# Splitting tile inputs before they are turned, and turning them by DMA instead of on TensorE

**Profile.** How to read it: one execution, slowest core, us unless ns; L and a number is a source line. 1 busy time by engine, 2 the same in 40 slices (tenths; PEclk the granted TensorE clock), 3 DMA queues, 4 the chain that set the end, 5 groups by cost and what they waited for, 6 DMA issues and landing times.

```text
span 1106.3 us, 25765 instructions
## 1 busy us (share of the span) xinstructions
PE 1047.9 (95%) x10103; PEld 711.9 (64%) x10103; DVE 946.3 (86%) x2121; ACT 578.9 (52%) x877; POOL 645.2 (58%) x758
## 2 busy tenths in 40 slices
PE   7877999999999999999999999999999999999575
PEld 6644666666666666666666666666666666666443
DVE  6988987788888998889888998889888898888685
ACT  3543544455555555555455555555555555556144
POOL 2235543456676666666676666666676656665446
PEclk9999999999999999999999999999999999999779
DMA  9324212222212222122312322223222323221200
GB/s 357 125 63 87 44 35 49 49 49 49 46 37 49 54 49 52 36 54 54 45 40 48 54 50 45 43 54 54 49 39 45 44 45 42 41 42 27 44 1 34
DMA packets 156119, 61.47 MB, mean 56 GB/s; under 512 B 137104, under 2 KB 153056, under 8 KB 155488
## 3 DMA queue, kind: packets, MB, share of 16 engines
q1 hardware_dynamic: 155840, 59.79, 25.5%
q10 hardware_dynamic: 160, 0.04, 0.0%
HBM read 22.06 MB, written 4.19 MB: 24 GB/s over the span
## 4 chain that ended last, share of the span: by engine, by line
PE 82%; DVE 9%; issue 2%; POOL 2%; ACT 1%; DMA 0%; POOLq 0%; SPq 0%; DVEq 0%
PE bank L912 28%; PE bank L994 14%; PE bank L959 14%; PE bank L977 7%; PE bank L945 7%; PE bank L1026 2%; PE bank L1097 2%; PE bank L1116 2%; PE bank L1076 1%; PE bank L1009 1%; PE bank L1109 1%; PE bank L1195 1%; DVE k_l L1951 1%; DVE v_l L1729 0%; DVE a_l L1969 0%
## 5 line engine op out<-in xcount | busy, mean ns | idle before, releaser
L1339 ACT ACTIVATE q_h<-bank,vecs 128x512 f16<-128x512 f32 x128 | 88.0, 687 | 180.0 <-PE bank L912 179.7
L1969 DVE SCALAR_TENSOR_TENSOR a_l<-bank,vecs,a_h 128x512 f16<-128x512 f32 x124 | 92.6, 747 | 64.8 <-ACT a_h L1371 64.8
L994 PE MATMUL bank<-wo_h,a_h 128*128 128x256 f16 x480 | 130.7, 272 | 3.3 <-issue 0.5
L994 PE MATMUL bank<-wo_h,a_l 128*128 128x256 f16 x480 | 130.8, 272 | 0.0
L994 PE MATMUL bank<-wo_l,a_h 128*128 128x256 f16 x480 | 130.7, 272 | 0.0
L1563 POOL TENSOR_TENSOR scores<-scores,row_max 128x512 f32<-128x512 f32 x63 | 65.8, 1044 | 98.8 <-DVE row_max L1945 98.8
L977 PE MATMUL bank<-p_T,v_h 128*128 128x128 f16 x1024 | 101.6, 222 | 11.9 <-issue 11.9
L1357 ACT ACTIVATE v_h<-bank 128x512 f16<-128x512 f32 x128 | 74.9, 585 | 72.3 <-PE bank L959 72.3
L977 PEld LDWEIGHTS bank<-p_T,v_h 128*128 128x128 f16 x1024 | 83.9, 99 | 34.9 <-issue 13.5
L1729 DVE TENSOR_TENSOR v_l<-bank,v_h 128x512 f16<-128x512 f32 x128 | 87.8, 686 | 21.4 <-ACT v_h L1357 21.0
L1359 ACT ACTIVATE k_h<-bank,vecs 128x512 f16<-128x512 f32 x128 | 87.4, 683 | 33.0 <-PE bank L912 32.7
(11 more groups left out here) (397 smaller groups left out, 3348.8 us busy)
## 6 DMA issues: line engine op xcount, KB each, us to landing
x_ring<-in_x_dram SPq DMA_DIRECT2D x32, 128.0 KB, 2.4
c_in<-in_ctx_dram SPq DMA_DIRECT2D x30, 128.0 KB, 2.1
out_dram<-y_out SPq DMA_DIRECT2D x27, 128.0 KB, 1.7
raw_k<-in_L_xattn_ki_w_dram SPq DMA_DIRECT2D x4, 512.0 KB, 6.0
raw_q<-in_L_xattn_q_w_dram SPq DMA_DIRECT2D x4, 512.0 KB, 10.1
raw_v<-in_L_xattn_vi_w_dram SPq DMA_DIRECT2D x1, 2048.0 KB, 18.1
x_ring<-in_L_xattn_nq_s_dram SPq DMA_DIRECT2D x1, 1024.0 KB, 9.6
ff_area<-in_L_xattn_nki_s_dram SPq DMA_DIRECT2D x1, 1024.0 KB, 11.6
```

Of the source, the lines that this page charges most:

```text
L994: mm = pe.matmul(bank_o[:, 0:DIM], a[:, quad % 2, h, s * P:(s + 1) * P], w[:, head * DIM:(head + 1) * DIM], start=h == 0 and i == 0, stop= ...
L1339: act.activation(q_h[:, j % 2, :, half], product_bank(j, "q")[:].rearrange("p (b t) -> p b t", t=SEQ), ACT.Identity, bias=vecs[:, j:j + 1] ...
L1969: dve.scalar_tensor_tensor(a_l[:, (u - 1) % 2, s, :], product_bank(j, "a")[:], value_bias(j), a_h[:, (u - 1) % 2, s, :], ALU.add, ALU.subt ...
```

**Starting point.**

| what | value |
|---|---|
| median of 3 runs | 1107.96 us (1107.81 to 1111.78) |
| the profiled execution's own time | 1108.2 us |
| its span in the trace | 1106.3 us |
| mean granted TensorE clock | 0.986 |
| TensorE matmul busy | 1047.9 us, 95% |
| VectorE busy | 946.3 us, 86% |
| GpSimd busy | 645.2 us, 58% |
| ScalarE busy | 578.9 us, 52% |
| chain that ended last, by engine | TensorE 82%, VectorE 9%, issue 2%, GpSimd 2%, ScalarE 1% |
| transposing DMAs, issue to landing | 3.2 us median, 128 of them |

**Computes.**

```python
x = x + attention(layernorm(x), ctx)         # ctx: 64 x 64 x 256
x = x + feed_forward(layernorm(x))

def attention(x, context):
    q = rms_norm(x @ q_w + q_b, nq_s)            # (64, 64, 16, 128)
    k = rms_norm(context @ ki_w + ki_b, nki_s)
    v = context @ vi_w + vi_b
    return softmax(q k^T / sqrt(128)) v @ o_w + o_b
```

**Modification.** In the main loop ScalarE rounds a block's fp32 inputs, laid side by side in one tile, to fp16 (split_h); GpSimd subtracts to get the low part (split_l); two DMAs then transpose the parts into the places that the products read. The four fp32 transposes on TensorE and VectorE's subtraction go away. The ScalarE operation moves to the front of its slot, the gram product and the DMAs' semaphores take over the waits, and a few operations of the first tile change slots. The first tile's own inputs, in the setup, are turned as before. The diff, cut to its core:

```diff
-        c_in = sb("c_in", [P, 2, DIM], F32)
-        xn = sb("xn", [P, 2, DIM], F32)
+        inputs = sb("inputs", [P, 2, 2 * DIM], F32)
+        xn, c_in = inputs[:, :, 0:DIM], inputs[:, :, DIM:2 * DIM]
...
+        split_h, split_l = (gy[:, i * DIM:(i + 1) * DIM].bitcast(F16) for i in range(2))
...
+        def turned_count(b):
+            return 16 * (b.value - BLOCKS + 1)
+
+        def gram_slot(turn, u):
+            return 2 if turn.first == 0 and u == 0 else QUAD * u + 1
+
+        def both_inputs(b, u):
+            return k["inputs"][:, u % 2, :]
...
 # sync
+                def turn_inputs(b, block_turn, u):
+                    if b.exists(n_blocks):
+                        if block_turn.first >= 2:
+                            sp.wait_ge(k_mm, HEADS * (block_turn.value - 1))
+                        for dst, src, ready, done in zip(inputs_of(block_turn.first), (split_h, split_l), (xc_hi, xc_lo), (xh_turned, xl_turned)):
+                            need(sp, ready, b, n_blocks)
+                            sp.dma_start_transpose(dst[:, u, :, :], src[:]).then_inc(done, 16)
+
                 def body(turn):
                     for u in range(BLOCKS):
+                        turn_inputs(*block_of(turn, u, 4))
                         turn_probs(at_tile(turn, 8, 2 * u - 1))
...
 # tensor
-                def turn_inputs(b, u, bank_p=bank_prep):
...
-                    for i in range(2 * KC):
-                        src = (norm, context)[i // KC](b, u)
-                        mm = pe.transpose(bank_p[:, i * P:(i + 1) * P], src[:, (i % KC) * P:(i % KC + 1) * P], ident[:])
-                    mm.then_inc(xc_mm, 1)
-
                 def gram_block(b, u, bank_p=bank_prep):
...
-                    need(pe, xc_lo, b, n_blocks)
                     if b.first < BLOCKS:
+                        need(pe, xc_lo, b, n_blocks)
                         pe.wait_ge(gram_lo, 2 * len(GRAM_PARTS))
+                    else:
+                        pe.wait_ge(xh_turned, turned_count(b))
+                        pe.wait_ge(xl_turned, turned_count(b))
...
-                        if s == 0 and late_slot(turn, j) != 0:
-                            turn_inputs(ahead, u)
                         if s == 0:
                             ff_up(fresh + -1, 0)
+                        if j == gram_slot(turn, u):
+                            gram_block(ahead, u)
                         if s == 1:
-                            gram_block(ahead, u)
                             ff_up(fresh + -1, 1)
...
 # scalar
+                        if s == 0 and late_slot(turn, j) != 0:
+                            inputs_high(block_of(turn, u, 4)[0], u)
...
-                        if s == 0 and late_slot(turn, j) != 0:
-                            inputs_high(turn, block_of(turn, u, 4)[0], u)
...
-                        need(act, xc_mm, b, n_blocks)
-                        act.activation(inputs_of(b.first // BLOCKS)[0][:, u, :, :].rearrange("p s t -> p (s t)"), bank_p[:],
-                                       ACT.Identity).then_inc(xc_hi, 1)
+                        need(act, xn_done, b, n_blocks)
+                        act.wait_ge(c_loaded[u], quarter_count(b, u))
+                        if b.first > BLOCKS:
+                            act.wait_ge(xh_turned, turned_count(b + -1))
+                            need(act, gy_step, b + -1, n_blocks, GY_STEPS, 3)
+                        else:
+                            act.wait_ge(gy_step, 3 * BLOCKS)
+                        act.activation(split_h[:], both_inputs(b, u), ACT.Identity).then_inc(xc_hi, 1)
...
 # gpsimd
+                def inputs_low(b, u):
+                    if b.exists(n_blocks):
+                        need(pool, xc_hi, b, n_blocks)
+                        if b.first > BLOCKS:
+                            pool.wait_ge(xl_turned, turned_count(b + -1))
+                        pool.tensor_tensor(split_l[:], both_inputs(b, u), split_h[:], ALU.subtract).then_inc(xc_lo, 1)
...
                             pool.tensor_tensor(by_batch(shifted), by_batch(scores), over_keys(row_max),
                                                ALU.subtract).then_inc(shift_done, 1)
+                        if late_slot(turn, j) == 1:
+                            inputs_low(Item(BLOCKS), 0)
+                        if s == 0 and late_slot(turn, j) != 0:
+                            inputs_low(ahead, u)
                         b = fresh + -2
                         if s == 0 and b.exists(n_blocks):
                             need(pool, gq_step, b, n_blocks, GQ_STEPS)
...
 # vector
-                def inputs_low(b, u, bank_p=bank_prep):
-                    if b.exists(n_blocks):
-                        need(dve, xc_hi, b, n_blocks)
-                        in_h, in_l = inputs_of(b.first // BLOCKS)
-                        low(in_l[:, u, :, :].rearrange("p s t -> p (s t)"), bank_p[:],
-                            in_h[:, u, :, :].rearrange("p s t -> p (s t)"), xc_lo)
...
-                        if s == 0 and late_slot(turn, j) != 0:
-                            inputs_low(ahead, u)
```

More of the change, by code:

```diff
@@ L633, in main @@
         ph_turned, pl_turned = sem("ph_turned"), sem("pl_turned")
+        xh_turned, xl_turned = sem("xh_turned"), sem("xl_turned")
         q_lo, k_lo, v_lo, av_lo, o_added = (sem(n) for n in ("q_lo", "k_lo", "v_lo", "av_lo", "o_added"))
@@ L753, in main @@
         d_work = (wq_h, wq_l, wk_h, wk_l, wv_h)
-        d_early, d_late = k["c_in"][:].rearrange("p u d -> p (u d)").bitcast(BF16), inputs_of(n_tiles)[1][:].rearrange("p u s t -> p (u s t)").bitcast(BF16)
+        d_early, d_late = k["inputs"][:, 0, :].bitcast(BF16), inputs_of(n_tiles)[1][:].rearrange("p u s t -> p (u s t)").bitcast(BF16)
         d_norms = inputs_of(n_tiles)[0][:].rearrange("p u s t -> p (u s t)").bitcast(F32)
@@ L783, in d_hn_of @@
         def d_hn_of(lo, hi):
-            return d_span(k["xn"][:, 0, :], d_norms, lo, hi)
+            return d_span(k["xn"][:, 1, :], d_norms, lo, hi)
         def d_hconst_of(i, lo, hi):
@@ L919, in q_project @@
                         if j == 0:
-                            need(pe, xc_lo, at_tile(turn, BLOCKS, BLOCKS - 1), n_blocks)
+                            if turn.first == 0:
+                                pe.wait_ge(xc_lo, BLOCKS)
+                            else:
+                                pe.wait_ge(xh_turned, turned_count(at_tile(turn, BLOCKS, BLOCKS - 1)))
+                                pe.wait_ge(xl_turned, turned_count(at_tile(turn, BLOCKS, BLOCKS - 1)))
                         project(product_bank(j, "q"), wq_h, wq_l, j, 0, turn.first).then_inc(q_mm, 1)
@@ L1016, in gram_block @@
                         return
-                    need(pe, xc_lo, b, n_blocks)
                     if b.first < BLOCKS:
+                        need(pe, xc_lo, b, n_blocks)
                         pe.wait_ge(gram_lo, 2 * len(GRAM_PARTS))
+                    else:
+                        pe.wait_ge(xh_turned, turned_count(b))
+                        pe.wait_ge(xl_turned, turned_count(b))
+                    if b.first > BLOCKS:
+                        need(pe, fs_done, b + -1, n_blocks)
                     if b.first == BLOCKS - 1:
@@ L1125, in body @@
                         q_project(turn, n, j)
-                        if late_slot(turn, j) == 1:
-                            turn_inputs(Item(BLOCKS), 0)
                         head_scores(n + -1, at_tile(turn, 8, (j - 1) // 2), (j - 1) % 2)
@@ L1340, in body @@
                                            ACT.Identity, bias=vecs[:, j:j + 1]).then_inc(q_hi, 1)
-                        if late_slot(turn, j) == 1:
-                            inputs_high(turn, Item(BLOCKS), 0)
+                        if s == 0 and late_slot(turn, j) != 0:
+                            inputs_high(block_of(turn, u, 4)[0], u)
                         b = fresh + -1
@@ L1357, in body @@
                             act.activation(v_h[:, u % 2, s, :], product_bank(j, "v")[:], ACT.Identity).then_inc(v_hi, 1)
+                            if late_slot(turn, j) == 1:
+                                inputs_high(Item(BLOCKS), 0)
                             need(act, k_mm, n, n_heads)
@@ L1458, in last_probs_high, with inputs_high @@
                     act.activation(by_half(probs_h), halves_of(probs), ACT.Identity).then_inc(probs_hi, 1)
-                def inputs_high(turn, b, u, bank_p=bank_prep):
+                def inputs_high(b, u):
                     if b.exists(n_blocks):
-                        need(act, xc_mm, b, n_blocks)
-                        act.activation(inputs_of(b.first // BLOCKS)[0][:, u, :, :].rearrange("p s t -> p (s t)"), bank_p[:],
-                                       ACT.Identity).then_inc(xc_hi, 1)
+                        need(act, xn_done, b, n_blocks)
[3 more added lines that the diff above has]
+                            need(act, gy_step, b + -1, n_blocks, GY_STEPS, 3)
+                        else:
```

(15 more changed lines are left out.)

**After the run.** The kernel now needs 2.0% more time.

| | before | changed |
|---|---|---|
| median | 1108.73 us (1107.81 to 1111.78, 4 runs) | 1132.14 us (1131.34 to 1133.05, 4 runs) |
| ratio, 95% interval | | 1.020 (1.0182 to 1.0217) |
| span of the profiled execution | 1106.3 us | 1130.9 us |
| TensorE busy | 1047.9 us, 95% | 1038.7 us, 92% |
| VectorE busy | 946.3 us, 86% | 933.0 us, 83% |

The change makes the kernel slower by 23.4 us. TensorE and VectorE did less work and the kernel took longer.

The account below looks back on a forecast made before the run. The prediction took a loop through VectorE, GpSimd and ScalarE to set the pace, with TensorE following. From 1108 us, +22 us for GpSimd's subtraction and -3 us for the first groups gave 1127 us, range 1108 to 1135 us.

Parts of the forecast that it names:

- a loop outside TensorE sets the pace: Steady state: VectorE, GpSimd and ScalarE set the pace and TensorE follows closely, so its saved 0.44 us a block isn't won.
- GpSimd had no room behind row_max: GpSimd waits 1.72 us for row_max; the new subtraction, put between the row_max subtraction and the rounding, falls inside the loop.
- The size: In the 8th to 28th groups of four heads, GpSimd's new subtraction adds 1.05 us each, about +22 us.
- VectorE's saved subtraction only lengthens a wait: VectorE loses one subtraction a block, just ahead of a wait, so only that wait grows.
- ScalarE's split and the two DMAs cost nothing: The split falls into ScalarE's idle time; both transposing DMAs should land before the gram product needs them.
- The term for the first groups: In six groups before the 8th, without rounding, TensorE's 0.44 us may come back: about -3 us.
- The end: The last four groups of four heads don't change.

**Why the prediction was right, and where one of its terms was not.**

The main cause: GpSimd's new 128 x 512 subtraction stands in a closed loop of waits that sets the pace, and lengthens each of 21 groups of four heads by 1.12 us, 23.5 us together. The loop runs through VectorE's row_max, GpSimd's row_max subtraction and rounding of g_tmp, GpSimd's product of the probabilities, ScalarE's probs_h and v_h, and VectorE's v_l and all that VectorE does up to the next row_max. In the other half of the group, which has no rounding, it comes back over the row_max subtraction and ScalarE's exponentials and a_h to VectorE's a_l, which waits 1.14 us for them. Between 270 and 930 us of the kernel before, VectorE waits 43 times for a_h (49.4 us) and 21 times for v_h (5.8 us), and otherwise only 0.2 us once. With the subtraction moved ahead of the row_max subtraction, where GpSimd waits anyway, the changed kernel took 1108.74 us instead of 1132.14 us; with an operation of that size alone added at the same place of the kernel before, it took 1137.32 us against 1109.37 us.

- That a loop outside TensorE sets the pace, though TensorE is 95% busy: right. With three of four transposes left out the kernel took 1106.62 us against 1109.37 us, not 9 us less, and the 21 groups took the same 651.6 to 651.9 us with and without these transposes. What gave it away was small: in the chain of waits one output product of the group took 1.47 us where others take 1.31 us, with 0.13 us of "issue" before it, just as VectorE's q_l, for which that product waits, ended.
  The Trainium skill, page "Perfetto Trace Analysis", section "Identifying the Most-Contended Engine", says to optimize the engine with the highest occupancy first, and to judge TensorE by its model FLOPs utilization (MFU) and the busy share of its weight loads, not by that of its matmuls. Its weight loads were busy 64% here and VectorE 86%, so among these shares VectorE comes first. The trace agrees in that VectorE is part of the loop; but a subtraction cut from VectorE just ahead of one of its waits gained nothing (1106.91 against 1106.62 us).
- That GpSimd had no room behind row_max, at 58% busy: right. Its 1.7 us of idle time lie ahead of row_max; behind it four operations follow without a gap.
- The size, 21 times 1.05 us or +22 us: measured 21 times 1.12 us, +23.5 us. The operation took 1.16 us alone and 1.11 us in the row, a little over the estimate; this term was 1.5 us too small. The same subtraction from PSUM took VectorE 0.68 us. The Trainium skill, page "GPSIMD Engine Reference", section "Engine selection", puts GpSimd at about half of VectorE's speed for elementwise work with two inputs; the trace has 1.16 against 0.68 us, 1.7 times as long.
- That VectorE's saved subtraction only lengthens a wait: right. Its wait for v_h was 0.25 us before, 0.77 us in the kernel with transposes and subtraction cut, and 0.84 us in the kernel with the moved subtraction.
- That ScalarE's split and the two DMAs cost nothing: right in the steady part. The split falls between two waits for TensorE, and the low part lands about 3 us before the gram product.
- The term for the first groups, about -3 us: wrong in sign. Together the stretch up to the 8th group cost 3.4 us. Between 148 and 265 us, where the rounding hasn't begun, the changed kernel does win back 2.3 us: 0.98 us in the first of four groups and 0.43 to 0.44 us in each of the others, the size that was forecast. But it lost 5.7 us up to 148 us, 3.9 us of them between about 80 and 99 us. In that stretch its trace shows TensorE waiting 3.1 us for turned probabilities, whose first DMA transpose landed 7.6 us after issue, right behind the issue of a load of 1 MB; before, the load was issued 2.7 us ahead of that transpose and not 0.55 us. Its granted clock is lower too: 0.94 on average from 60 to 148 us, against 0.98 before. TensorE was busy only 0.60 us between 81 and 84 us and ran at the 1.2 GHz level (granted 0.50) from 84 to 87 us; it was busy 0.41 us from 108 to 111 us and ran at that level from 111 to 114 us. As an estimate from the two means, 0.04 of 88 us is 3.5 us of TensorE's time. That the wait and the clock make up the 5.7 us was not tested. The kernels with only transposes or only GpSimd's operation changed, which have no new DMA, are also 5.4 and 2.7 us late there, at clocks of 0.94 and 0.96; the one with all new DMAs and the subtraction moved is 2.4 us late at 0.98. So the DMAs alone don't explain it, and part of it varies from one build or run to another.
- The end, taken as unchanged: 2.3 us came back there, 2.0 of them behind the last row_max subtraction. The kernels with only transposes or only GpSimd's operation changed are 3.5 and 1.2 us faster there than the kernel before as well, so this is not shown to come from the change. The three terms 3.4 + 23.5 - 2.3 make the 24.6 us between the spans, where the forecast had -3 + 22 + 0 = 19 us. The first groups missed by 6.4 us and the end, forecast as unchanged, took 2.3 us of that back, so that 1127 us came as near to 1132.14 us as it did is partly luck.

**What to carry to other kernels.**

Before work is moved to an engine that looks half idle, find where in its program order the idle time lies: an operation of 1.16 us was free ahead of the instruction that waits, and cost its full length behind it. When one engine is 95% busy and another waits little, look for small, regular gaps of the busy one that end exactly as an operation elsewhere ends; if the chain from that operation closes on itself through waits of other engines, only what shortens the loop helps. Leaving out part of the computation (here the transposes) tells cheaply about how much an optimization of that part can bring.

**What was not expected of the hardware.**

A DMA transpose of 128 x 512 fp16 landed a median 2.5 us after its issue, less than the 3.2 us of the ones for the probabilities (128 x 1024). But one of those, issued 0.55 us after a 1 MB load, took 7.6 us; in the kernel with the subtraction moved, issued 0.54 us after it, 6.2 us; and in the kernel before, issued 2.7 us after it, 3.4 us. Behind GpSimd's operation a wait for its own semaphore left 0.08 us idle (1.35 us from start to start for an operation of 1.27 us), where without the wait the next one started 0.05 us before the profile's end of the operation (1.11 us for 1.16 us).
